# A new order of all work items, with the remainders r1 on VectorE, in an eight-core attention and expert-layer kernel

**Trace summary.** The page is one execution under the profiler, slowest core; times in us unless marked ns, Lnnn a source line. Parts: engine busy times, 40 slices in busy tenths (PEclk is TensorE's granted clock), DMA queues, the critical chain, the costliest instruction groups (busy, mean ns, idle before and its releaser), DMA issues.

```text
span 112.6 us, 3142 instructions; the slowest of 8 cores (109.0 to 112.6 us)
## 1 busy us (share of the span) xinstructions
PE 102.3 (91%) x1182; PEld 79.1 (70%) x1182; DVE 86.8 (77%) x265; ACT 74.4 (66%) x175; POOL 36.8 (33%) x100
## 2 busy tenths in 40 slices
PE   6889999999975999999979998977899999999991
PEld 6777665957965999889546556343455576999991
DVE  5966996979998268885699999999796323597852
ACT  2223468776893279599989968105868799966550
POOL 7569640647053066330657470101100101020000
PEclk9998888899999599999999999999999999999999
DMA  3879920000000000000000000000000000000000
GB/s 54 219 140 270 333 103 3 0 0 0 3 0 0 6 0 0 0 0 6 0 3 0 6 0 0 6 0 0 0 6 0 6 3 6 0 6 0 3 23 23
DMA packets 1855, 3.46 MB, mean 31 GB/s; under 512 B 176, under 2 KB 1456, under 8 KB 1840
## 3 DMA queue, kind: packets, MB, share of 16 engines
q1 hardware_dynamic: 1408, 2.92, 9.5%
q10 hardware_dynamic: 432, 0.34, 1.1%
HBM read 3.13 MB, written 0.13 MB: 29 GB/s over the span
## 4 chain that ended last, share of the span: by engine, by line
PE 41%; DVE 25%; issue 12%; ACT 8%; POOL 6%; DMA 5%; SPq 1%; DVEq 0%; ACTq 0%; POOLq 0%
DVE mx L904 11%; PE ps L1292 8%; PE ps L1259 6%; PE ps L1148 5%; DMA xs<-in_x 5%; PE ps L1244 4%; PE ps L1066 4%; ACT kst L526 3%; PE ps L1302 3%; PE ps L1221 2%; PE ps L1132 2%; POOL psel L650 2%; DVE kst L526 2%; POOL tmp L490 1%; ACT qst L536 1%
## 5 line engine op out<-in xcount | busy, mean ns | idle before, releaser
L904 DVE TENSOR_REDUCE mx<-ps 128x1 f32<-128x768 f32 (+3 forms) x22 | 23.6, 1120 | 3.0 <-PE ps L1223 2.9
L760 ACT ACTIVATE pt<-ps 128x512 f32<-128x512 f32 (+3 forms) x30 | 18.9, 685 | 3.6 <-PE ps L1249 2.1
L1221 PE MATMUL ps<-kst,qst 128*128 128x512 bf16 (+1 forms) x48 | 13.1, 345 | 1.3 <-DVE mx L904 1.1
L1259 PE MATMUL ps<-pt,vg 128*32 128x128 f32 (+3 forms) x240 | 11.2, 301 | 0.5 <-DVE mx L904 0.5
L1148 PE MATMUL ps<-xT,qT 128*128 128x512 f32 (+3 forms) x24 | 10.3, 552 | 0.0
L1161 PE MATMUL ps<-vo,pselT 128*128 128x128 f32 x72 | 10.2, 298 | 0.0
L1244 PEld LDWEIGHTS ps<-qst,kst 64*128 64x128 bf16 x240 | 5.4, 94 | 6.5 <-issue 3.1
L1244 PE MATMUL ps<-qst,kst 64*128 64x64 bf16 (+3 forms) x240 | 8.2, 196 | 1.8 <-ACT qst L546 0.8
L1161 PEld LDWEIGHTS ps<-vo,pselT 128*128 128x128 f32 x72 | 9.5, 210 | 0.0
L627 POOL CAST pad<-mx 128x8 bf16<-128x8 f32 x8 | 1.7, 218 | 23.4 <-DVE mx L904 23.4
L546 ACT COPY qst<-ps 64x256 bf16<-64x256 bf16 x12 | 4.4, 366 | 6.6 <-PE ps L1207 6.6
(11 more groups left out here) (185 smaller groups left out, 251.2 us busy)
## 6 DMA issues: line engine op xcount, KB each, us to landing
w<-in_wts SPq DMA_DIRECT2D x1, 1024.0 KB, 10.3
w<-in_wts SPq DMA_DIRECT2D x1, 962.0 KB, 7.7
xs<-in_x SPq DMA_DIRECT2D x2, 128.0 KB, 3.4
xs<-in_x SPq DMA_DIRECT2D x1, 256.0 KB, 5.4
cst<-in_place SPq DMA_DIRECT2D x1, 224.0 KB, 4.0
w<-in_wqkvo ACTq DMA_DIRECT2D x1, 132.0 KB, 3.5
w<-in_wqkvo ACTq DMA_DIRECT2D x1, 128.0 KB, 3.8
out<-xo SPq DMA_DIRECT2D x2, 64.0 KB, 1.6
```

The source lines that it names most:

```text
L760: nc.scalar.activation(pt[:, n % NPT, :, :, 0:wdt], two("s2", n, 2 * CH).rearrange("p (a n q) -> p a n q", a=2, n=4)[:, :, :, 0:wdt], ACT. ...
L904: v.tensor_reduce(mx[:, g, p:p + np_], two("m", n, np_ * keys).rearrange("p (n k) -> p n k", n=np_), AX_X, ALU.max, negate=True).then_inc( ...
L1221: last = mm(both[:, at:at + wdt], ql, kst[:, p + i, k0:k0 + wdt], start=True, stop=not diag)
L1259: last = mm(bank[32 * i:32 * i + 32, :, at:at + half], vg[:, kb, 4 * quad + i, :], pt[:, n % NPT, :, i, 0:half], start=first, stop=final)
```

**Starting point.**

| | of the kernel before |
|---|---|
| time, median of 3 | 113.36 us |
| profiled execution | 114.39 us |
| span of the slowest core in it | 112.6 us (core 2) |
| span of core 6 in it | 109.7 us, clock 1.000 |
| busy on the slowest core: TensorE / VectorE / ScalarE / GpSimd | 91% / 77% / 66% / 33% |
| core 6, VectorE busy in 50 to 60, 60 to 70, 70 to 80 us | 8.93, 9.85, 9.33 us |
| core 6, VectorE busy in 30 to 40, 40 to 50 us | 7.82, 7.99 us |
| core 6, TensorE busy in 80 to 90 us | 9.79 us |
| core 6, two copies of line 521 on VectorE at 43.75 us | 0.48 us |
| core 6, item y on VectorE at 61.47, 62.47 and 65.92 us | 0.47, 0.25 and 0.60 us |
| core 6, r1 of one group on GpSimd, mean of 3 | 914 ns |

**Computes.**

```python
# x: 2 x 1024 x 128, float32
x = x + topk_attention(layernorm(x))      # one head, causal, the best 8 keys of a row, then softmax
z = layernorm(x)
# second layer, 16 heads of 8
h = rms(z, n1_w)
q, k = rms(heads(h @ wq.T), qn_w), rms(heads(h @ wk.T), kn_w)
ao = softmax(causal(q @ k.T * 8 ** -0.5)) @ heads(h @ wv.T) @ wo.T   # columns 0..31 set to 0
z = z + ao
xf = rms(z, n2_w)
probs = softmax(xf @ gate_w.T)            # 4 experts, the best 2 weighted, gelu and silu experts
out = x + z + sum(wts[e] * expert_e(xf))  # expert part: columns 0..31 set to 0
```

**Modification.** Item r1 goes to VectorE for all four groups (before: VectorE for g = 1 alone, GpSimd for the other three), and SCHEDULE is replaced as a whole. All items are the same; their order on every engine and many PSUM banks differ. The diff, with the stretches of the list around select.7, r1 and y:

```diff
 SIDE = {"zc": "vvpv",
         "kn": "vppp",
-        "r1": "pvpp",
+        "r1": "vvvv",
         "lo": "vppp",
...
-select.5 exp.6 zT.0@0 top.7 av.2@1 takez.0 turn.4@2 negm.7 choose.7 takeT.4 turn.5@4 kq.0@0 exp.7 select.6 select.7 av.3@2 x1.2 rden.5 av.4@3 stats.2
-x1.3 rden.6 stats.3 z.2 takeT.5 turn.6@1 zc.1 z.3 x1.4 takekq.0 zT.1@6 stats.4 takeT.6 rms.0 av.5@0 rms.1 takez.1 rden.7 eps.1 seed.0 kq.1@1 x1.5
-rms.2 stats.5 turn.7@2 rms.3 takekq.1 z.4 rms.4 z.5 zc.2 kn.0 av.6@0 takeT.7 rms.5 eps.2 rms.6 hi.0 seed.1 zT.2@1 r1.0 x1.6 moreh.0 rms.7 stats.6
-rms.8 kn.1 v.0@0 rms.9 mid.0 av.7@2 more.0 takez.2 lo.0 takeV.0 hi.1 kq.2@0 r1.1 moreh.1 keyT.0@1 mid.1 keyT.1@3 takekq.2 x1.7 lo.1 more.1 qT.0@2
...
-seed.2 kq.3@1 takeQ.1 rms.12 v.3@2 rms.13 kn.2 rms.14 own.0@3 takekq.3 m.1@6 takeO.0 rms.15 m.2@0 takeV.1 mr.1 hi.2 own.1@3 takeV.2 qT2.0@4 r1.2
-moreh.2 rms.16 m.3@6 mr.2 most.1 seed.3 takeO.1 rms.17 mid.2 m.4@0 mr.3 takeQ2.0 lo.2 qT2.1@3 m.5@4 takeQ2.1 rms.18 more.2 most.2 rms.19 mr.4 s2.0@6
-kn.3 takeV.3 keyT.4@3 e2.0 keyT.5@2 mr.5 s2.1@0 hi.3 qT.2@6 e2.1 r1.3 moreh.3 v2.0@7 takeQ.2 takeK.4 s2.2@4 s2.3@0 most.3 v2.1 takeK.5 e2.2 qT2.2@3
-qT2.3@6 y.0 e2.3 v2.2 takeQ2.2 mid.3 m.6@4 y.1 takeQ2.3 more.3 lo.3 m.7@0 mr.6 e2.4 s2.4@2 v2.3 root.3 mr.7 qT.3@6 s2.5@4 most.4 takeQ.3 e2.5 s2.6@0
-keyT.6@2 y.2 keyT.7@3 e2.6 sums.0 m.8@4 takeK.6 takeK.7 m.9@0 mr.8 s2.7@6 e2.7 m.10@2 mr.9 m.11@6 m.12@4 mr.10 m.13@0 most.5 mr.11 m.14@2 mr.12 v2.4@6
...
+choose.6 takeT.3 zT.0@7 exp.6 rden.4 top.7 av.3@4 takez.0 turn.4@0 x1.3 negm.7 choose.7 takeT.4 turn.5@2 kq.0@4 takeT.5 stats.3 av.4@7 select.6 exp.7
+z.2 av.5@0 x1.4 z.3 zc.1 eps.1 select.7 rden.5 rden.6 stats.4 zT.1@7 takekq.0 x1.5 stats.5 z.4 rms.0 turn.6@0 takez.1 rms.1 takeT.6 kq.1@2 v.0@3 zc.2
+z.5 rden.7 seed.0 turn.7@4 takekq.1 rms.2 rms.3 eps.2 av.6@0 rms.4 takeT.7 rms.5 kn.1 kn.0 takeV.0 av.7@1 rms.6 hi.0 x1.6 seed.1 stats.6 r1.0 moreh.0
+rms.7 rms.8 mid.0 zT.2@0 rms.9 x1.7 takez.2 stats.7 z.6 lo.0 own.0@1 own.1@2 zc.3 hi.1 v.1@3 z.7 more.0 takeO.0 kq.2@0 eps.3 takeO.1 r1.1 takeV.1 y.0
+keyT.0@1 mid.1 moreh.1 keyT.1@2 takekq.2 lo.1 y.1 more.1 zT.3@3 takeK.0 root.3 rms.10 keyT.2@0 rms.11 takeK.1 keyT.3@1 y.2 qT.0@4 takeK.2 takeQ.0
+qT.1@2 most.0 v.2@5 takeQ.1 m.0@6 takez.3 mr.0 takeK.3 kq.3@0 v.3@2 seed.2 m.1@3 takekq.3 rms.12 kn.2 rms.13 qT2.0@1 rms.14 mr.1 m.2@6 takeV.2
+takeQ2.0 rms.15 hi.2 m.3@3 most.1 mr.2 moreh.2 m.4@0 rms.16 m.5@5 r1.2 seed.3 mr.3 mid.2 qT2.1@7 takeQ2.1 lo.2 rms.17 s2.0@3 mr.4 most.2 e2.0 kn.3
...
```

More of the change, by code:

```diff
@@ L164 @@
 SCHEDULE = """
[L165 to L168, removed]
@@ L169 @@
-choose.3 exp.3 rden.1 rden.2 turn.1@7 top.4 scores.5@1 choose.4 negm.4 select.3 takeT.1 turn.2@3 exp.4 top.5 av.0@0 av.1@4 vo.1@7 x1.0 negm.5 select.4
-x1.1 stats.0 turn.3@0 stats.1 takeT.2 choose.5 scores.6@4 takeT.3 takevo.1 z.0 rden.3 zc.0 exp.5 z.1 rden.4 scores.7@6 eps.0 top.6 choose.6 negm.6
-select.5 exp.6 zT.0@0 top.7 av.2@1 takez.0 turn.4@2 negm.7 choose.7 takeT.4 turn.5@4 kq.0@0 exp.7 select.6 select.7 av.3@2 x1.2 rden.5 av.4@3 stats.2
-x1.3 rden.6 stats.3 z.2 takeT.5 turn.6@1 zc.1 z.3 x1.4 takekq.0 zT.1@6 stats.4 takeT.6 rms.0 av.5@0 rms.1 takez.1 rden.7 eps.1 seed.0 kq.1@1 x1.5
@@ L173 @@
-rms.2 stats.5 turn.7@2 rms.3 takekq.1 z.4 rms.4 z.5 zc.2 kn.0 av.6@0 takeT.7 rms.5 eps.2 rms.6 hi.0 seed.1 zT.2@1 r1.0 x1.6 moreh.0 rms.7 stats.6
-rms.8 kn.1 v.0@0 rms.9 mid.0 av.7@2 more.0 takez.2 lo.0 takeV.0 hi.1 kq.2@0 r1.1 moreh.1 keyT.0@1 mid.1 keyT.1@3 takekq.2 x1.7 lo.1 more.1 qT.0@2
-stats.7 takeK.0 v.1@4 rms.10 keyT.2@0 z.6 rms.11 zc.3 takeK.1 keyT.3@5 z.7 takeQ.0 zT.3@1 eps.3 most.0 takeK.2 m.0@2 takeK.3 qT.1@0 takez.3 mr.0 v.2@5
-seed.2 kq.3@1 takeQ.1 rms.12 v.3@2 rms.13 kn.2 rms.14 own.0@3 takekq.3 m.1@6 takeO.0 rms.15 m.2@0 takeV.1 mr.1 hi.2 own.1@3 takeV.2 qT2.0@4 r1.2
@@ L181 @@
[L181 to L192, removed]
@@ L193 @@
-hb.27@3 act.26 hb.28@0 act.27 hb.29@2 act.28 down.4@1 glu.3 act.29 out.4 down.5@0 down.6@2 out.5 down.7@1 out.6 out.7
+idle.0@0 lower.0 pads.0 pads.1 values.0 pads.2 pads.3 ln.0 ln.1 agg.0 root.0 idle.1@0 ln.2 ln.3 agg.1 xn.0 idle.2@0 root.1 xn.1 fold.0@0 xn.2 xT.0@1
+takefold.0 fold.1@2 takeX.0 xn.3 idle.3@0 ln.4 takefold.1 ln.5 q.0@0 ln.6 takeq.0 ln.7 nqk.0 xT.1@1 bias.0 agg.2 idle.4@2 idle.5@2 takeX.1 scores.0@0
+scores.1@1 top.0 q.1@2 choose.0 root.2 top.1 vo.0@3 takeq.1 choose.1 xn.4 scores.2@2 negm.0 takevo.0 negm.1 xn.5 scores.3@4 exp.0 xn.6 exp.1 select.0
@@ new lines @@
+xn.7 turn.0@3 xT.2@0 select.1 bias.1 takeT.0 top.2 turn.1@1 takeX.2 av.0@3 top.3 takeT.1 q.2@0 negm.2 choose.2 exp.2 negm.3 select.3 choose.3 vo.1@1
+takeq.2 rden.0 rden.1 select.2 av.1@2 takevo.1 x1.0 scores.4@5 x1.1 exp.3 rden.2 stats.0 stats.1 z.0 scores.5@0 top.4 takeT.2 choose.4 turn.2@7
+scores.6@2 top.5 negm.4 exp.4 rden.3 z.1 negm.5 choose.5 eps.0 select.4 turn.3@4 av.2@7 top.6 exp.5 scores.7@5 x1.2 stats.2 zc.0 negm.6 select.5
+choose.6 takeT.3 zT.0@7 exp.6 rden.4 top.7 av.3@4 takez.0 turn.4@0 x1.3 negm.7 choose.7 takeT.4 turn.5@2 kq.0@4 takeT.5 stats.3 av.4@7 select.6 exp.7
@@ new lines @@
+qT.1@2 most.0 v.2@5 takeQ.1 m.0@6 takez.3 mr.0 takeK.3 kq.3@0 v.3@2 seed.2 m.1@3 takekq.3 rms.12 kn.2 rms.13 qT2.0@1 rms.14 mr.1 m.2@6 takeV.2
+takeQ2.0 rms.15 hi.2 m.3@3 most.1 mr.2 moreh.2 m.4@0 rms.16 m.5@5 r1.2 seed.3 mr.3 mid.2 qT2.1@7 takeQ2.1 lo.2 rms.17 s2.0@3 mr.4 most.2 e2.0 kn.3
+qT2.2@7 rms.18 more.2 s2.1@0 rms.19 v2.0@3 takeQ2.2 takeV.3 mr.5 keyT.4@4 e2.1 keyT.5@2 hi.3 qT.2@7 takeK.4 most.3 v2.1 takeQ.2 takeK.5 s2.2@0 s2.3@4
+r1.3 qT2.3@6 e2.2 moreh.3 mid.3 m.6@1 takeQ2.3 more.3 lo.3 v2.2 mr.6 e2.3 m.7@6 m.8@4 most.4 mr.7 m.9@0 qT.3@2 mr.8 keyT.6@6 keyT.7@7 takeK.6 takeQ.3
@@ new lines @@
+v2.3 s2.4@4 takeK.7 e2.4 sums.0 s2.5@6 mr.9 m.10@2 e2.5 m.11@4 mr.10 m.12@0 most.5 m.13@6 mr.11 qT2.4@2 v2.4@3 takeQ2.4 v2.5 mr.12 e2.6 s2.6@4
+back.0@2 mr.13 s2.7@0 e2.7 m.14@4 v2.6 mr.14 v2.7 m.15@0 most.6 qT2.5@6 inverse.0 mr.15 m.16@4 takeQ2.5 e2.8 heads.0 s2.8@6 sums.1 s2.9@0 mr.16 m.17@2
+mr.17 e2.9 m.18@4 m.19@6 mr.18 e2.10 m.20@0 most.7 s2.10@2 mr.19 qT2.6@4 v2.8@5 v2.9 mr.20 takeQ2.6 s2.11@6 e2.11 v2.10 m.21@2 e2.12 s2.12@0 mr.21
+v2.11 s2.13@6 back.1@4 e2.13 s2.14@2 inverse.1 v2.12 heads.1 root.4 e2.14 qT2.7@0 s2.15@6 e2.15 takeQ2.7 s2.16@1 s2.17@3 v2.13 sums.2 e2.16 v2.14
@@ new lines @@
+v2.15 e2.17 s2.18@6 v2.16@0 e2.18 x2.0 s2.19@1 s2.20@3 e2.19 v2.17 v2.18 e2.20 s2.21@5 s2.22@1 v2.19 e2.21 v2.20 e2.22 v2.21 s2.23@3 e2.23 s2.24@5
+s2.25@1 aoT.0@7 v2.22 takeA.0 s2.26@3 e2.24 proj.0@7 v2.23 e2.25 x2.1 s2.27@5 v2.24 e2.26 base.0 s2.28@1 e2.27 v2.25 x2.2 v2.26 e2.28 sums.3 s2.29@3
+xfT.0@5 e2.29 v2.27 takeF.0 v2.28 act.0 v2.29 hb.0@1 hb.1@2 hb.2@3 hb.3@0 gate.0@4 back.2@5 act.1 logits.0 logits.1 act.2 back.3@1 logits.2 act.3
+inverse.2 hb.4@2 logits.3 heads.2 logits.4 hb.5@3 silu.0 gtanh.0 inverse.3 act.4 win.0 hb.6@0 heads.3 act.5 hb.7@2 win.1 act.6 weights.0 aoT.1@1 win.2
@@ new lines @@
+hb.8@3 act.7 silu.1 takeA.1 win.3 weights.1 hb.9@2 win.4 weights.2 act.8 weights.3 proj.1@0 weights.4 act.9 hb.10@1 x2.3 hb.11@3 weights.5 act.10
+hb.12@2 x2.4 act.11 hb.13@0 base.1 act.12 hb.14@1 root.5 glu.0 act.13 down.0@3 glu.1 act.14 weights.6 x2.5 down.1@0 weights.7 weights.8 xfT.1@1
+down.2@2 out.0 takeF.1 down.3@4 out.1 out.2 hb.15@3 hb.16@0 out.3 act.15 hb.17@1 act.16 gate.1@2 act.17 hb.18@3 logits.5 logits.6 hb.19@0 logits.7
+act.18 logits.8 hb.20@1 silu.2 act.19 logits.9 hb.21@2 win.5 gtanh.1 act.20 hb.22@0 win.6 act.21 weights.9 hb.23@1 win.7 weights.10 act.22 silu.3
@@ L194 @@
+win.8 hb.24@0 weights.11 win.9 act.23 weights.12 weights.13 hb.25@2 weights.14 act.24 hb.26@1 act.25 hb.27@3 weights.15 act.26 weights.16 hb.28@0
+weights.17 act.27 hb.29@2 glu.2 act.28 down.4@1 glu.3 act.29 out.4 down.5@0 down.6@2 out.5 down.7@1 out.6 out.7
 """
```

**Outcome.** Change in run time: -3.5%.

| | before | after |
|---|---|---|
| time, median of 4 | 113.29 us (113.01 to 113.36) | 109.03 us (108.90 to 110.06) |
| ratio after / before | | 0.9648, 95% interval 0.9587 to 0.9709 |
| span of the slowest core, profiled execution | 112.6 us | 107.2 us |
| span of core 6 in it | 109.7 us | 107.2 us |

What follows compares the result with a forecast made beforehand. VectorE was taken to bound the kernel up to about 74 us, with TensorE nearly full behind; terms summed to 2.5 us less, half counted: 113.36 - 1.25 gives 112.1 us, 8 times in 10 between 110.2 and 113.8.

Steps and rivals of the forecast that it cites:

- The stall of zc.1: Near 31 us, VectorE's zc.1 stands still beside GpSimd's select.7; putting it ahead of select.7 was to save 1.65 us.
- I count half of it: The 2.5 us saved ahead of 74 us was halved to 1.25 us for GpSimd's kn and lo, y, r1.0 and TensorE.
- some tenths near 40 us: Near 40 us, a further saving of some tenths of a us from GpSimd's r1 instructions being gone.
- 0.7 for the copies: At 59 us, VectorE's two copies no longer run beside GpSimd's r1: 0.7 us less.
- 1.3 for y: Item y leaves VectorE's full stretch behind 52 us for one with 2 us idle in 10: 1.3 us less.
- 1.1 against for r1: r1 costs VectorE 0.56 us each for three more groups, two in the full stretch: 1.1 us more.
- The way to the slower side: mr.0 starts later behind some 2 us of VectorE work, r1 adds 1.1 us: 113.9 us; slower by over 0.3%: 0.22.

**Why the prediction was right in its direction and wrong in its size.**

**Main cause.** In before, VectorE's two instructions of zc.1 started 0.12 us behind GpSimd's subtraction of two 128x1024 tensors and stood still until it ended: 2.50 us in place of 0.48. TensorE ran dry for 1.9 us, and behind that gap some cores fell to half their clock for some microseconds (55 of 176 core spans had a mean clock under 0.99, at least one in each of 22 runs). The new list puts zc.1 ahead. With a single wait that takes this overlap away, and nothing else changed, the kernel took 110.05 in place of 113.4 us, a ratio of 0.971 against 0.9648 for the whole change. Cores at full clock gained 2.0 us by it; the clock alone, told apart by idle matmuls that fill the gap, is worth 1.1 to 1.5 us.

**What bounds the kernel.** The prediction had VectorE as the bound up to 74 us and nearly full engines behind. That held as a statement of where a gain must be made: of the 2.92 us that core 6 gained by the start of zT.1, 2.49 were left at the end. It did not hold as a picture of 31 to 34 us, where VectorE and TensorE stood still together.

**The stall of zc.1, priced at 1.65 us less.** Right in cause and near in size. On cores at full clock, taking it away brought 2.0 us (median span 109.6 to 107.6 us). The two instructions take 0.48 us undisturbed, so 2.0 and not 1.65 was lost. The prediction took its measure from the same pair for the group before, 0.85 us at 22.70, and that ran beside a two-tensor subtraction of GpSimd too (21.72 to 23.26 us).

**"I count half of it".** The step that failed, together with the next one. The terms summed to 2.5 us (2.55, without the "some tenths near 40 us", which the sum left out), and this was halved to 1.25 for what might absorb it: GpSimd's kn and lo, y and r1.0 ahead of the first keys, few gaps left in TensorE. At full clock the change brought 2.7 us (109.6 to 106.9). That this is nearly the whole sum is in part luck. The stall was 0.35 us more than its term, and the other three (0.7 for the copies, 1.3 for y, 1.1 against for r1) sum to 0.9 us, where all that the changed kernel has over the one with the wait alone is 0.7 us (107.6 to 106.9). The fear was not empty either: with the wait alone zT.1 started at 31.65 us and mr.0 at 46.82, in the changed kernel at 30.45 and 46.50 (medians over the cores), so of 1.2 us more at zT.1 0.3 were left at mr.0. But the stall, the largest term, was not to be halved: with the wait alone all 2.0 us of it stayed to the end. The chain of waits already had 2.15 us of issue at this place with TensorE waiting at its end, which is a reason to count the stall in full.

**The clock, left out.** The prediction priced the change on a core at full clock, but the time is that of the slowest of eight. In the runs of before 55 of 176 core spans had a mean clock under 0.99 and were some 1.6 us longer (111.2 against 109.6 us), and every one of the 22 runs had at least one. With the stall kept and the gap of TensorE filled by idle matmuls, 1 of 64 spans was, and the time fell to 111.96 us, by 1.1 to 1.5 us. The sum put this at nothing. In the whole change the slowest core's lag behind those at full clock fell from 2.0 to 0.3 us, so 1.7 us of the 4.3 lie here. The page showed the trace of it: a digit 5 in its row of the granted clock, for 36.6 to 39.4 us on the slowest core (core 2), where the gap ends at 35.01 us.

**r1 on VectorE: 0.7 us less at 59 us, 1.1 us more for the instructions.** Both durations came out (0.47 in place of 1.18 us for the copies, 0.54 us for one r1), and in the order of before the move does nothing: 113.07 us alone, ratio 0.9962 (0.9913 to 1.0011). What the prediction missed is that the new order needs it. With r1 back on GpSimd the new order took 113.33 us, since r1.0 stands behind kn.1 there, the first reduction mr.0 comes 1.3 us later and TensorE's wait ahead of the first s2 grows from 0.93 to 1.79 us, which again costs clock.

**y moved, 1.3 us.** It runs at 41.24 to 44.80 us now, in a stretch with idle time, as foreseen. No run priced it by itself, but it was too dear: from the start of mr.0 to the end of the last addition into the output the kernel takes 58.83 us with the wait alone, where y still stands behind mr.0, and 58.33 us when changed (medians over the cores). So y, r1 and the rest of the order together brought 0.5 us there.

**The way to the slower side.** It had mr.0 starting later because y and parts of group 3 stand ahead of the first keys. mr.0 started 2.06 us earlier (46.85 against 48.91 us). Its figure does not follow from its terms either: 2 us later and 1.1 us for r1, less under 2 us won back, is at least 1.1 us more, 114.5 and not 113.9 us.

**What stays open.** Between the kernel with the one wait (110.05 us, 107.6 us at full clock) and the changed one (109.03 us, 106.9 us) lie 0.7 us at full clock that no run took apart. By the profiled executions (medians over the cores) 0.3 us of it lies ahead of the start of mr.0 (46.82 against 46.50 us) and 0.5 us behind. The start of the kernel can have brought no more than the first part, though the first MAX8 is at 9.88 in place of 12.15 us on core 6, where the fourfold xn on VectorE took 2.33 us in before alongside GpSimd's addition of two tensors; which item of the order brought the second part is not shown. Why one core falls to the lower clock behind a gap and its neighbour does not stays open as well.

**What to carry to other kernels.**

Look in the timelines for a VectorE instruction that works in SBUF alone, takes a multiple of its usual time and ends with a two-tensor instruction of GpSimd: reorder, or let GpSimd wait those tenths. When the time is that of the slowest of several cores, price a gap of TensorE twice, once as the wait and once as what the clock does behind it, and look at the granted clock of every core. A move between engines and a new order are not to be priced apart: here neither without the other brought a gain that can be told (ratios 0.9962 and 0.9972), and one wait in the right place brought most of it (0.971).

**What the runs showed of the hardware.**

- A gap of TensorE already of 1.8 to 1.9 us, after full work, is at times followed by 1.2 GHz: in before (gap 1.9 us) in 55 of 176 core spans the mean clock was under 0.99, in the new order with r1 back on GpSimd (longest wait 1.79 us) in 26 of 56, with the overlap put back into the changed kernel (2.88 us) in 23 of 24, in the changed kernel (0.93 us) in 2 of 32. These are counts of spans and not of traced falls, and one traced span at 0.984 had its fall in the start of the kernel. Two cores with the same gap in the same execution differ (0.50 and 1.00 at 36 to 38 us, in the order of before with r1 on VectorE). A span under 0.99 is about 1.6 us longer (111.2 against 109.6 us). The Trainium skill, "TensorE: Matmul & The Clock Gate", section "Why this matters for your kernels", warns of gaps above about 3 us; the gaps here are all shorter (1.79 to 2.88 us), and the measurement decides.
- Thirty idle matmuls, 1.84 us of work that nobody needs, put into the gap of 1.9 us, made the kernel 1% faster (ratio 0.9901, 0.9868 to 0.9934).
- A VectorE reduction over SBUF was not slowed beside GpSimd's two-tensor instruction (0.55 against 0.54 us), while these were, each beside such an instruction: two tensor_scalar (2.50 in place of 0.48 us), two copies (1.18 in place of 0.48) and a scalar_tensor_tensor with two tensors of SBUF (1.22 in place of 0.21). With the overlap moved from zc.1 to that last instruction it cost TensorE no gap.
